# The first four steps of a software pipeline, rewritten: loads, biases, row product and weight split

## The diff under test

Only the first four steps differ in what they compute and when, but for one place: relu of layer 1 stands behind gelu tile 3, not behind tile 1, in all middle steps.

- The first image's Wi comes in four chunks, each with its own semaphore, and Wi lies chunk by chunk in memory. The index steps are ordered so that the expert is known after 5 of 10.
- Images 0 and 1 take the bias bo from a third row of rows0, added by VectorE, instead of an adding DMA of GpSimd.
- For images 0 and 1 the row product uses six products with unexchanged matrices instead of four with exchanged rows.
- w2 is loaded in step 2, split by ScalarE at the end of step 2 and by VectorE alone at the start of step 3 (four pieces) and behind the stencil's rows (two).
- The loads of grids, x and constants are ordered anew, and the Euler step of images 0 and 1 stands at the end of the stencil's step instead of the start of the next.

```diff
@@ SP, loads
-            sp.wait_ge(index_step, INDEX_STEPS)
+            sp.wait_ge(index_step, EXPERT_STEP)
...
                     if is_step(j, odd, 0):
-                        sp.dma_start(wo_sb[0][:, BI:], wo[bass.ds(e, 1)].rearrange("o p c -> (o p) c")[:, BI:]
-                                     ).then_inc(wi_ahead, 16)
-                        sp.dma_start(wi_sb[:, :, :I0 // 2], wi_e[:, :, :I0 // 2]).then_inc(wi_ahead, 16)
-                        sp.dma_start(wi_sb[:, :, I0 // 2:], wi_e[:, :, I0 // 2:]).then_inc(wi_loaded, 16)
+                        for c in range(CHUNKS):
+                            sp.dma_start(wi_sb[:, c], wi_e[:, c]).then_inc(first_wi[c], 16)
+                            if c == 0:
+                                sp.dma_start(wo_sb[0][:, BI:], wo[bass.ds(e, 1)].rearrange("o p c -> (o p) c")[:, BI:]
+                                             ).then_inc(first_bi, 16)
...
                     if is_step(j, odd, 0):
-                        load_x(at)
+                        sp.wait_ge(first_wi[CHUNKS // 2], 16)
                     if is_step(j, odd, 1):
+                        load_x(At(0, 0, 0))
                         sp.dma_start(grid_sb[:], grids).then_inc(grids_loaded, 16)
+                    if is_step(j, odd, 2):
+                        layer2_raw_loads()
                     wait(sp, o_mm, at.n - 1)
@@ ACT, step
                 gelu_h(l0, range(2))
+                gelu_h(l0, range(2, 4))
                 relu(l2)
-                gelu_h(l0, range(2, 4))
-                centre_factor(ln0)
+                if not is_step(j, odd, 2):
+                    centre_factor(ln0)
                 sums(ln3)
-                if is_step(j, odd, 3):
-                    split_layer2(slice(1))
                 gelu_h(l0, range(4, IT))
                 x2_high(l2)
-                if is_step(j, odd, 3):
-                    split_layer2(slice(1, None))
...
                 split(new, range(CHUNKS // 2, CHUNKS))
+                if is_step(j, odd, 2):
+                    centre_factor(ln0)
+                    split_layer2()
                 gelu_a(l2)
@@ POOL
-                if is_step(j, odd, 3):
-                    split_layer2()
@@ DVE
+            def add_first_bias(at):
+
+                dve.wait_ge(x_loaded[at.buf], 32)
+                nc.vector.tensor_tensor(x_sb[at.buf][:], x_sb[at.buf][:],
+                                        rows0_sb[at.buf][:, 2].unsqueeze(1).to_broadcast([P, ST, H]), ALU.add
+                                        ).then_inc(first_bias, 1)
@@ DVE, step
-                if l2.on:
+                if l2.on and not (isinstance(l2.n, int) and l2.n < 2):
                     euler_step(l2)
...
+                first = isinstance(j, int) and 2 * j + odd < 4
+                if first:
+                    if l0.on and not ln0.on:
+                        add_first_bias(l0)
+                        split(new, range(CHUNKS))
+                        layer0_statistics(l0)
+                        centred0(l0)
+                        row_factors()
+                        return
+                    if ln0.on and not l2.on:
+                        scaled0(ln0)
+                        stencil_rows(ln0)
+                        add_first_bias(l0)
+                        split(new, range(CHUNKS))
+                        column_factors()
+                        stencil_columns(ln0)
+                        euler_step(ln0)
+                        layer0_statistics(l0)
+                        centred0(l0)
+                        return
+                    if not l0.on:
+                        split(new, range(CHUNKS))
+                        return
+                    split_layer2(0, W2_FIRST)
+                    x2_low(l2)
+                    scaled0(ln0)
+                    stencil_rows(ln0)
+                    split_layer2(W2_FIRST, len(w2_raw))
+                    split(new, range(2))
+                    hidden_low(l2)
+                    split(new, range(2, CHUNKS))
+                    stencil_columns(ln0)
+                    euler_step(ln0)
+                    layer0_statistics(l0)
+                    centred0(l0)
+                    add_layer2_beta()
+                    return
@@ PE, rows_of_stencil
+                if is_unexchanged(at):
+                    pe.wait_ge(prep_step, PREP_STEPS * at.n + PREP_ROWS)
+                    wait(pe, final_step, at.n)
+                    for m, parts in enumerate((((TP0, p_plus, 0), (TM0_OWN, p_minus, 0), (TP_CORNER, p_plus, 1)),
+                                               ((TM_CORNER, p_minus, 0), (TP1_OWN, p_plus, 1), (TM1, p_minus, 1)))):
+                        for n, (matrix, operand, half) in enumerate(parts):
+                            mm = nc.tensor.matmul(l1_ps[:, m, :], const_sb[:, matrix], operand[:, half, :],
+                                                  start=(n == 0), stop=(n == 2))
+                    mm.then_inc(l1_mm, 1)
+                    return
@@ PE, step
                 first_l2 = isinstance(l2.n, int) and l2.n == 0
+                if is_step(j, odd, 2):
+                    pe.wait_ge(consts_loaded, 16)
+                    rows_of_stencil(ln0)
                 if first_l2:
                     project(l0, 1)
                     pe.wait_ge(w2_loaded, 32)
-                    pe.wait_ge(w2_split_step, len(w2_raw))
+                    pe.wait_ge(w2_split_step, W2_FIRST)
...
-                if ln0.on:
-                    if isinstance(ln0.n, int) and ln0.n == 0:
-                        pe.wait_ge(consts_loaded, 32)
+                if ln0.on and not is_step(j, odd, 2):
                     rows_of_stencil(ln0)
                 if l3.on and not ended:
                     up_product(l3)
+                if first_l2:
+                    pe.wait_ge(w2_split_step, len(w2_raw))
                 if l2.on:
                     layer2_out(l2, c)
```

More of the change, by code:

```diff
@@ L67 @@
 EXPERT, MLP, ADAPTER, DOMAIN = (k * B for k in range(4))
-TP0, TP1, TM0, TM1, IDENT = range(5)
+TP0, TP1, TM0, TM1, IDENT, TP1_OWN, TM0_OWN, TP_CORNER, TM_CORNER = range(9)
+EXCHANGED = 2
 LN_STEPS, LN_RESID, LN_STATS = {0: 9, 2: 6, 3: 2}, 1, {0: 5, 2: 5, 3: 1}
@@ L95, in stencil_constants @@
     assert not plus[P, hi].any() and not minus[P - 1, lo].any()
+    own = [plus[hi, hi].copy(), minus[lo, lo].copy(), plus[hi, lo].copy(), minus[lo, hi].copy()]
     plus[P, hi], minus[P - 1, lo] = minus[P - 1, hi], plus[P, lo]
-    tiles = [plus[lo, lo], plus[hi, hi], minus[lo, lo], minus[hi, hi], np.eye(P, dtype=np.float32)]
+    tiles = [plus[lo, lo], plus[hi, hi], minus[lo, lo], minus[hi, hi], np.eye(P, dtype=np.float32)] + own
     ends = np.array(near + far + far[::-1] + near[::-1], np.float32)
@@ L113, in sem @@
             return ctx.enter_context(nc.semaphore(name))
-        const_sb = sb("const_sb", [P, 5, P])
+        const_sb = sb("const_sb", [P, 9, P])
         ends_sb = sb("ends_sb", [P, 2, 2, 4])
@@ L142, in program @@
         two = range(2)
-        wi_sb = sb("wi_sb", [P, KT, I0])
+        wi_sb = sb("wi_sb", [P, CHUNKS, KT, CHUNK])
         xT_sb = sb("xT_sb", [P, KT, S])
-        wi_hi, wi_lo = sb("wi_hi", [P, KT, I0], F32R), sb("wi_lo", [P, KT, I0], F32R)
+        wi_hi, wi_lo = (sb(name, [P, CHUNKS, KT, CHUNK], F32R) for name in ("wi_hi", "wi_lo"))
         xT_hi, xT_lo = sb("xT_hi", [P, KT, S], F32R), sb("xT_lo", [P, KT, S], F32R)
@@ L148, in program @@
         x_sb = [sb(f"x_sb{i}", [P, ST, H]) for i in two]
-        rows0_sb = [sb(f"rows0_sb{i}", [P, 2, H]) for i in two]
+        rows0_sb = [sb(f"rows0_sb{i}", [P, 3, H]) for i in two]
         b2b_sb = [sb(f"b2b_sb{i}", [P, 2]) for i in two]
@@ L182, in program @@
         shift3 = sb("shift3", [P, 1])
[L185 to L190, removed]
+        w2_raw = [(hA, W1_NR, NA), (x3[0], W1_TSR, ST), (y[0], W1_SR, ST), (y[1], W1_SR + ST, ST),
+                  (x3[1], W2_TSR, ST), (r[3], W3_SR, ST)]
+        assert sum(size for _, _, size in w2_raw) == L2_BLOCKS
+        W2_FIRST = 4
         h_ps = ps("h_ps", [P, 4, S])
@@ L205, in program @@
         w2_raw_loaded, wi_loaded = sem("w2_raw_loaded"), sem("wi_loaded")
-        wi_ahead = sem("wi_ahead")
+        first_xT, first_bi, first_wi = sem("first_xT"), sem("first_bi"), [sem(f"first_wi{c}") for c in range(CHUNKS)]
+        small_loaded = sem("small_loaded")
         wo_loaded = [sem(f"wo_loaded{i}") for i in two]
@@ L222, in program @@
         edges_act, edges_swapped = sem("edges_act"), sem("edges_swapped")
+        first_bias = sem("first_bias")
         x_bias_added, x2_bias_added, x3_beta_added, y_beta_added = (
@@ L237, in program @@
         sp_passed, dve_passed, pool_passed = sem("sp_passed"), sem("dve_passed"), sem("pool_passed")
-        INDEX_STEPS, GRID_STEPS, FILLS = 10, 7, 13
+        INDEX_STEPS, EXPERT_STEP, GRID_STEPS, GRID_CENTRE, FILLS = 10, 5, 7, 5, 13
         def wait(eng, s, value):
@@ L256, in is_step, with is_unexchanged @@
```

(125 more changed lines are left out.)

11 lines of the change are left out of this document (4 added, 7 removed).

## What the kernel has to compute

```python
# layer 0: an expert of 8, with residual and layer norm
h = gelu(x @ Wi[e] + bi[e]);  r = h @ Wo[e] + bo[e] + x
f = layernorm(r) * gamma[e] + beta[e]
# layer 1: one explicit step of a stencil equation, derivatives along rows (axis 1) and columns (axis 2)
Af, Bf = A_grid * f, B_grid * f
df = -(grad(Af[0], 1) + grad(Af[1], 2)) + 0.5 * (grad2(Bf[0], 1) + grad2(Bf[1], 2) + 2 * mixed(Bf[2]))
x2 = maximum(f + df * dt, 0)
# layer 2: one of three small networks (or none), residual, layer norm
x3 = layernorm(x2 + mlp[c](x2)) * gamma2 + beta2
# layer 3: adapter 256 -> 64 -> 64 -> 256, residual, layer norm
out = layernorm(x3 + up(expert[d](gelu(down(x3))) + emb[d])) * g3 + b3
```

## Baseline

| what | value |
|---|---|
| median of 3 runs | 401.32 us (399.16 to 403.26) |
| profiled execution, its time | 399.56 us |
| profiled execution, its span | 397.9 us |
| TensorE (PE) busy | 369.7 us, 93% |
| VectorE (DVE) busy | 325.5 us, 82% |
| ScalarE (ACT) busy | 247.3 us, 62% |
| GpSimd (POOL) busy | 144.4 us, 36% |
| mean granted TensorE clock | 0.981 |

### Profiler output for the unedited kernel

One profiled execution on the slowest core, in us unless ns is written; L12 is line 12 of the kernel. 1 busy time (PEld: TensorE's weight loads), 2 busy tenths in 40 slices (PEclk: granted clock), 3 DMA queues, 4 the chain that ended last, 5 costly groups with the idle time before them and its releaser, 6 DMA issues.

```text
span 397.9 us, 9024 instructions
## 1 busy us (share of the span) xinstructions
PE 369.7 (93%) x2342; PEld 324.6 (82%) x2343; DVE 325.5 (82%) x739; ACT 247.3 (62%) x601; POOL 144.4 (36%) x239
## 2 busy tenths in 40 slices
PE   8879895999999999999999999999999999988871
PEld 6778775989888898989898989898998989866750
DVE  1369999999769998999995999999986968886464
ACT  1635291657739494949495585858582955646552
POOL 0101161323325362626261444444441613544451
PEclk9998996999999999999999999999999999999997
DMA  6997790939329594959594595959590953324424
GB/s 214 339 352 254 259 340 14 309 71 317 63 81 285 156 284 109 296 127 297 131 297 93 197 232 191 238 186 243 184 245 7 303 119 61 78 37 82 87 49 111
DMA packets 33854, 73.00 MB, mean 183 GB/s; under 512 B 9506, under 2 KB 12066, under 8 KB 29730
## 3 DMA queue, kind: packets, MB, share of 16 engines
q1 hardware_dynamic: 24178, 55.39, 40.1%
q0 software_dynamic: 8928, 16.26, 24.2%
q10 hardware_dynamic: 720, 1.00, 0.8%
HBM read 64.48 MB, written 4.19 MB: 173 GB/s over the span
## 4 chain that ended last, share of the span: by engine, by line
PE 70%; DVE 7%; ACT 4%; DMA 3%; issue 3%; POOL 2%; ACTq 0%; SPq 0%; DVEq 0%; POOLq 0%
PE o_ps L1071 21%; PE h_ps L1043 17%; PE l2o_ps L1043 7%; PE l2h_ps L1043 6%; PE l_ps L1181 3%; PE l_ps L1182 3%; PE l2h_ps L1121 3%; PE pair_ps L1085 3%; PE pair_ps L1158 2%; PE pair_ps L1173 2%; DMA wi_sb<-in_wi 2%; ACT r L563 1%; DMA p_plus<-edges 1%; POOL rstd L408 1%; PE h_ps L1080 1%
## 5 line engine op out<-in xcount | busy, mean ns | idle before, releaser
L1071 PE MATMUL o_ps<-wo_sb,hT 128*128 128x256 f32 x512 | 116.6, 382 | 0.7 <-ACT hT L594 0.7
L1071 PEld LDWEIGHTS o_ps<-wo_sb,hT 128*128 128x128 f32 x512 | 95.0, 190 | 13.9 <-issue 1.2
L594 ACT ACTIVATE hT<-h_ps,wo_sb 128x256 f32<-128x256 f32 x128 | 51.9, 472 | 67.9 <-PE h_ps L1043 60.9
L1043 PE MATMUL h_ps<-xT_hi,wi_lo 128*128 128x256 f32 x256 | 73.7, 288 | 5.9 <-ACT hT L594 3.3
L1043 PE MATMUL h_ps<-xT_hi,wi_hi 128*128 128x256 f32 x256 | 73.1, 286 | 0.0
L1043 PE MATMUL h_ps<-xT_lo,wi_hi 128*128 128x256 f32 x256 | 73.1, 285 | 0.0
L1043 PEld LDWEIGHTS h_ps<-xT_hi,wi_lo 128*128 128x128 f32 x256 | 49.7, 194 | 6.9 <-issue 6.2
L1043 PEld LDWEIGHTS h_ps<-xT_lo,wi_hi 128*128 128x128 f32 x256 | 49.7, 194 | 0.1
L1043 PEld LDWEIGHTS h_ps<-xT_hi,wi_hi 128*128 128x128 f32 x256 | 49.7, 194 | 0.0
L877 DVE TENSOR_TENSOR wi_lo<-wi_sb,wi_hi 128x512 fp32r<-128x512 f32 x64 | 41.1, 685 | 0.4 <-ACT wi_hi L556 0.4
L563 ACT ACTIVATE r<-r,norm_shift,rstd 128x256 f32<-128x256 f32 x64 | 35.1, 604 | 9.8 <-POOL norm_shift L410 9.8
(11 more groups left out here) (137 smaller groups left out, 893.1 us busy)
## 6 DMA issues: line engine op xcount, KB each, us to landing
wo_sb<-in_wo SPq DMA_DIRECT2D x15, 1028.0 KB, 9.3
wi_sb<-in_wi SPq DMA_DIRECT2D x15, 1024.0 KB, 5.4
xT_sb<-in_xT SPq DMA_DIRECT2D x16, 256.0 KB, 2.8
x_sb<-in_x SPq DMA_DIRECT2D x16, 256.0 KB, 9.7
rows_sb<-in_rows SPq DMA_DIRECT2D x16, 256.0 KB, 11.2
x_sb<-in_bias POOLq DMA_DIRECT2D x16, 256.0 KB, 9.9
x<-in_bias POOLq DMA_DIRECT2D x16, 256.0 KB, 7.0
x<-beta_sb POOLq DMA_DIRECT2D x15, 256.0 KB, 3.3
```

The lines of the kernel that those rows point to most:

```text
L594: nc.scalar.activation(hT[at.buf][:, it, :], h_ps[:, it % 4, :], ACT.Gelu, bias=wo_sb[at.buf][:, BI + it:BI + it + 1]).then_inc(h_act, 1)
L1043: mm = nc.tensor.matmul(target, lhs, rhs, start=(n == 0), stop=(n == len(passes) - 1))
L1071: mm = nc.tensor.matmul(o_ps[:, s, :], hT[at.buf][:, it, s * P:(s + 1) * P], wo_sb[at.buf][:, it * H:(it + 1) * H], start=(it == 0), stop= ...
```

## Timing with the edit

New time over old: 1.0077, so slower.

| what | before | after |
|---|---|---|
| median of all runs on the same chips | 400.53 us (14 runs) | 403.48 us (14 runs, 401.92 to 405.64) |
| ratio after to before, 95% interval | | 1.0077 (1.0057 to 1.0096) |
| profiled execution: time, span | 399.56 us, 397.9 us | 405.64 us, 404.0 us |
| mean granted TensorE clock there | 0.981 | 0.973 |

The kernel became 0.8% slower.

What follows compares the result with a forecast made beforehand. The first 70 us were taken as bound by TensorE's waits, with VectorE full behind them. Gains of 1.5 + 3.3 + 4.3 + 1.7 + 1.3 = 12.1 us, less 3.5, gave 401.3 - 8.6 = 392.7 us, range 388 to 398.5.

Steps and rivals of the forecast that it cites:

- relu's new place in the steady steps: Middle steps: no cost was named; relu no longer ahead of tiles 2 and 3 counted only within step 2's 3.3 us gain.
- Later steps keep what is won: Steps after the opening: full on TensorE, they keep the gain, as VectorE still has waits near 100 us.
- took off 3.5 us: Opening: deduction from the 12.1 us ceiling because VectorE stays full, its work nearly unchanged and only better ordered.
- First product 1.5 us sooner: Start of the kernel: chunked first weights let the first product start about 1.5 us sooner.
- 3.3 us of gelu waits: Step 2: gelu no longer behind the centre factor, relu no longer ahead of tiles 2 and 3; gain 3.3 us.
- the 1.7 us of clock in step 2: 30 to 40 us: TensorE's clock at 0.83 costs an estimated 1.7 us, expected back without the idle before it.
- 4.3 us for the low half of x2 (x2T_lo): Step 3: the low half of x2 goes ahead of image 1's stencil, where TensorE waited 4.3 us.
- 1.3 us of clock behind it: Layer-2 products after the long wait: 2.92 us against 1.62 us later, 1.3 us expected back.
- GpSimd's split of w2 slowed VectorE by about 4 us: 50 to 60 us: without GpSimd's split, three slow VectorE operations should give back about 4 us.

## Looking back

### Why the prediction was wrong

It forecast 392.7 us, faster by 8.6 us, and the kernel took 403.48 us beside 400.53 us. Two of its steps failed: it put relu's new place in the steady steps at nothing, and it let the later steps keep what the opening wins.

**The main cause is one line that the prediction gave a gain and no price: relu behind gelu tile 3, in every middle step.** It was put down only as a gain in the opening. Moved alone into the kernel before, it raised the time from 399.84 to 405.51 us (ratio 1.0129, 1.0073 to 1.0185); put back behind tile 1 with all else of the change kept, the time fell from 403.48 to 396.01 us. ScalarE has a hole of 0.60 us between gelu tiles 1 and 2, in which it waits for TensorE. A relu of 0.63 us there delays nothing that shows: tile 2 began 1.44 us after tile 0 with it and without it. Behind tile 3 it delays tiles 4 to 7 by 0.52 us. The second product of each step waits for the first six tiles, and TensorE is full: the 11 steps from 5 to 16 took 0.54 us more each on average, an ordinary one 0.52. The trace of before could have told it: in its middle steps that product began 0.05 to 0.06 us after the end of gelu tile 5, the sixth, and in the kernel after it is 0.04 to 0.05 us, so nothing was left for a relu ahead of it. The idle time on the page before hides this: it gives that product 0.7 us of waits for the gelu (hT) in the whole run.

The Trainium skill says, on the page "PSUM — Partial Sum Buffer", section "Engine vs sequencer instructions", that the queues of ScalarE, VectorE and GpSimd are strict FIFO. The trace agrees: tiles 4 to 7 began right as the work ahead of them ended, 4.20 us after tile 0.

**Later steps keep what is won: wrong.** Apart from relu, this is the step that failed. The opening did win 9.2 us by the start of step 4 in the profiles, near to the 8.6 forecast. That nearness is in part luck: as shown below, single terms missed both ways. Step 4 then took 27.4 us and not 19.9, and 1.8 us were left at step 5. VectorE was only 2.8 us ahead of the kernel before when it reached that step's layer-2 norm of image 0 (69.9 for 72.7 us), so TensorE ran into a 4.2 us wait for it, and the next products ran slowly (clock 0.73 from 70 to 80 us). With that norm moved ahead the wait went on to the transposed input of layer 3 (x3T) and the low half of layer 2's hidden values (hB_lo), 4.0 us together, and the time stayed at 403.75 us. With about 3.7 us of VectorE's splitting of the layer-2 weights (w2) taken away the time stayed at 403.49 us, and VectorE's wait for image 0's x2 grew from 0.5 to 2.6 us. The prediction had said itself that VectorE stays full and then took off 3.5 us; the later opening shows that this was too little. That VectorE's list alone sets step 4 fits the traces, but was not shown by taking away work in that step.

**First product 1.5 us sooner: too small.** It started at 9.1 us and not 11.9, 2.8 us sooner.

**3.3 us of gelu waits: mostly not won.** The prediction put them down to the centre factor and to relu ahead of tiles 2 and 3. In the kernel before they were two waits of TensorE. One, 1.0 us in step 3, ended with the tiles behind relu; it is gone. The other, 2.3 us in step 2, ended at 29.9 us, before the centre factor began. ScalarE's timeline of the kernel before:

```profile
28.93 1.57 ACT L594 ACTIVATE hT<-h_ps,wo_sb 128x256 f32<-128x256 f32 x4 [6.18 <-DMA wo_sb<-in_wo]
33.27 0.81 ACT L612 ACTIVATE w<-gc,one_sb,dt_sb 128x512 f32<-128x512 f32 x1 [2.77 <-DVE guv L783]
```

That gelu waits for image 1's bias bi, which lies at the end of the second wo, a load of 1 MB queued behind the grids and x. It still does. Kernel after, ScalarE's waits from 20 to 110 us, one line:

```profile
ACT hT L600 <- DMA wo_sb<-in_wo: 6.8, 1, 6.8
```

The change removed only the 2.8 us for the centre factor (w) that came behind it. The DMA engines were busy all the time then (share 1.02 from 20 to 30 us). TensorE stood still for 2.8 us, and the products behind that ran at a granted clock of 0.84 to 0.82 over 20 to 40 us. So the 1.7 us of clock in step 2 was not won either, and step 2 took 20.9 us and not 19.2. TensorE's timeline behind the wait, kernel after:

```profile
27.75 0.55 PE L1092 MATMUL h_ps<-xT_hi,wi_lo 128*128 128x256 f32 x1 [2.79 <-ACT hT L600]
28.11 0.42 PE L1092 MATMUL h_ps<-xT_lo,wi_hi 128*128 128x256 f32 x1
28.32 0.41 PE L1092 MATMUL h_ps<-xT_hi,wi_hi 128*128 128x256 f32 x1
```

They start 0.21 us apart at the lower of the two clock levels (granted clock 0.50 from 28 to 30 us); at full clock, just ahead of the wait, it is 0.12 us.

**4.3 us for the low half of x2 (x2T_lo) and 1.3 us of clock behind it: right.** Both are gone, and step 3 took 18.8 us instead of 27.1; the 1.0 us of gelu wait is part of that.

**GpSimd's split of w2 slowed VectorE by about 4 us: right.** The first column of dq, p_plus and p_minus took 2.31, 1.66 and 1.77 us while GpSimd was busy 6.30 of 10 us, and 0.16, 0.69 and 0.68 us without it, 4.2 us less in all. The Trainium skill, page "SBUF — State Buffer", section "Who interferes with whom", says that a VectorE instruction with two SBUF inputs contends with a GpSimd instruction that reads SBUF; the trace agrees.

**What the opening is worth by itself:** with relu put back, 396.01 us, a ratio to before of 0.9898 (0.984 to 0.9956). That is a gain of about 4 us, half of the forecast. In the execution profiled TensorE's clock happened to stay at 1.00 in step 2, so part of it may be luck. Between the two kernels with relu behind tile 3, 5.7 us and 3.0 us slower than the kernel before in their own sessions, the rest of the change gains 2.7 us.

### What to carry to other kernels

A line moved in a loop body is priced once per round, on the engine that runs it: look where that engine waits for another one, since work placed in such a hole cost nothing here, and work placed behind it was paid almost in full, because a result behind it was awaited at once. A gain on the engine that is first in a pipeline lasts only as far as the next full engine is ahead too; read at each step's start how far *both* came forward. When a change has several parts, run the one that touches the steady steps alone first.

### What was not expected of the hardware

In the kernel after, the profile counts 0.36 us of idle time ahead of a step's second product, waiting for the gelu tiles (hT), but an ordinary step grew by 0.52 us. The difference lies in the end that the profile gives the transposes ahead: it gives them 0.60 us, and yet in the kernel before the product started 0.43 us after the first of them. By start times (162.42 to 162.85 us before, 162.34 to 163.29 us after) the second product comes 0.52 us later.

The same opening ran at different granted clocks in different executions: from 30 to 40 us 0.82 with the whole change and 1.00 with relu put back, though the two differ in nothing that runs before step 3, and TensorE stood still just ahead for 2.8 and 2.9 us. Step 2 took 20.9 us in the one and 18.3 us in the other. What made the clock differ stays open.
